# Attention scores on 32-row tiles of TensorE in place of block-diagonal queries

### What is the reference?

```python
norm = 1.0 / np.sqrt(KEY_DIM)                        # KEY_DIM = 8
Q = jnp.einsum('bsd,hdk->hbsk', q, W_query)
K = jnp.einsum('bsd,hdk->hbsk', q, W_key)
V = jnp.einsum('bsd,hdv->hbsv', q, W_val)
scores = norm * jnp.einsum('hbqk,hbnk->hbqn', Q, K)
attn = jax.nn.softmax(scores, axis=-1)
heads = jnp.einsum('hbqn,hbnv->hbqv', attn, V)
out = jnp.einsum('hbqv,hve->bqe', heads, W_out)
```

### Which lines change?

The tensor `qblk`, its zeroing and its copies are gone. The queries stay stacked, in two buffers, and a score matmul now contracts over the 32 rows of its head alone, on a row tile of the array. A step is one head i of a group with both halves of the tokens, where it was two heads with one half. The shifted scores are made by two matmuls of 256 columns per step instead of one of 512, and for head `i ^ 2`, so that the matmuls of scores and of shifted scores are issued in turn on two different groups of 32 rows. The products of a group of heads are issued in one burst of both halves instead of two bursts.

```diff
-        qs = tmp("qs", [P, HG, S], F32R)
+        qs = [tmp(f"qs{i}", [P, HG, S], F32R) for i in range(2)]
         ks = [tmp(f"ks{i}", [P, HG, S], F32R) for i in range(2)]
-        qblk = [tmp(f"qblk{i}", [P, HG, HB, S], F32R) for i in range(2)]
...
-        STEPS = [(g, t, ip) for g in range(HG) for t in range(TB) for ip in range(2)]
+        STEPS = [(g, i) for g in range(HG) for i in range(HB)]
+        SHIFTED = [(g, i ^ 2) for g, i in STEPS]
...
+        def stack_of(i):
+            return slice(i * STACK, (i + 1) * STACK)
...
-                nc.gpsimd.memset(qblk[1][:, :, :, :].bitcast(F32), 0.0).then_inc(s["zero1"], 1)
...
-                def queries(b, half, par):
-
-                    sp.wait_ge(s["qs"], 2 * b + half + 1)
-                    for i in range(HB):
-                        r = slice(i * STACK, (i + 1) * STACK)
-                        g = slice(2 * half, 2 * half + 2)
-                        sp.dma_start(qblk[par][r, g, i, :].bitcast(F32), qs[r, g, :].bitcast(F32)).then_inc(s[f"qblk{half}"], 16)
-
...
-                        sp.dma_start(qblk[par][r:r + 2, 2 * half:2 * half + 2, i, :].bitcast(F32),
+                        sp.dma_start(qs[par][r:r + 2, 2 * half:2 * half + 2, :].bitcast(F32),
                                      mt[half][2 * i:2 * i + 2, :, :]).then_inc(s[f"mblk{half}"], 16)
...
-                            nc.vector.tensor_reduce(mx[:, qt, g, 2 * ip:2 * ip + 2], ring[k % 2][:, :, :], AX.X, ALU.max).then_inc(s["max"], 1)
+                            nc.vector.tensor_reduce(mx[:, :, g, i], ring[k % 2][:, :, :], AX.X, ALU.max).then_inc(s["max"], 1)
...
-                nc.vector.memset(qblk[0][:, :, :, :].bitcast(F32), 0.0).then_inc(s["zero0"], 1)
...
-                    nc.scalar.activation(pt[:, g % 2, nt, 2 * ip:2 * ip + 2, :], st[k % 2][:, :, :], ACT.Exp,
+                    nc.scalar.activation(pt[:, g % 2, :, i, :], st[k % 2][:, :, :], ACT.Exp,
                                          scale=ATTN_SCALE).then_inc(s["pt"], 1)
...
-                    for a in range(2):
-                        last = nc.tensor.matmul(ring[k % 2][:, a, :], qblk[par][:, g, 2 * ip + a, qt * P:(qt + 1) * P],
-                                                ks[par][:, g, :], start=True, stop=True)
-                    last.then_inc(s["s_ps"], 1)
+
+                def scores(b, k, par, qt):
+
+                    g, i = STEPS[k]
+                    r = stack_of(i)
+                    return nc.tensor.matmul(ring[k % 2][:, qt, :], qs[par][r, g, qt * P:(qt + 1) * P], ks[par][r, g, :],
+                                            start=True, stop=True)
...
-                    nc.tensor.matmul(st[k % 2][:, :, :].rearrange("p a n -> p (a n)"), ks[par][:, g, nt * P:(nt + 1) * P],
-                                     qblk[par][:, g, 2 * ip:2 * ip + 2, :].rearrange("p a n -> p (a n)"),
-                                     start=True, stop=True).then_inc(s["st_ps"], 1)
...
+                def shifted(b, k, par, nt):
+
+                    g, i = SHIFTED[k]
+                    r = stack_of(i)
+                    return nc.tensor.matmul(st[k % 2][:, nt, :], ks[par][r, g, nt * P:(nt + 1) * P], qs[par][r, g, :],
+                                            start=True, stop=True)
+
+                def both(b, k, par, front, back, nxt):
+
+                    if front:
+                        scores_free(b, k, nxt)
+                    if back and SHIFTS[k]:
+                        shifted_free(b - 1, SHIFTS[k][0], SHIFTS[k][-1])
+                    for half in range(TB):
+                        if front:
+                            last = scores(b, k, par, half)
+                            if half == TB - 1:
+                                last.then_inc(s["s_ps"], 1)
+                        for n in SHIFTS[k] if back else ():
+                            last = shifted(b - 1, n, 1 - par, half)
+                            if half == TB - 1:
+                                last.then_inc(s["st_ps"], 1)
+
+                def products(b, g, par):
+
+                    pe.wait_ge(s["pt"], 16 * b + HB * (g + 1))
+                    if g in (0, HG // 2):
+                        need(pe, s["us"], 2 * b - 1 + (g > 0))
+                    for nt in range(TB):
+                        for i in range(HB):
+                            last = nc.tensor.matmul(u[stack_of(i), g, :], vaug[par][:, nt, HB * g + i, :],
+                                                    pt[:, g % 2, nt, i, :], start=(nt == 0), stop=(nt == TB - 1),
+                                                    skip_group_check=True)
                     last.then_inc(s["pv"], 1)
...
-                        if back and k >= 3 and k % 2 == 1:
-                            products(b - 1, (k - 3) // 2, 1 - par)
+                        if back and k in (5, 9, 13):
+                            products(b - 1, k // 4 - 1, 1 - par)
```

More of the change, by code:

```diff
@@ L330, in attention @@
                  ["ht_ps", "ht", "ht_hi", "ht_lo", "v_ps", "v", "qk_ps", "qk_hs", "qs", "ks", "max",
-                  "qblk0", "qblk1", "s_ps", "nm_hi", "nm", "mt_ps", "mt", "mblk0", "mblk1", "st_ps", "pt", "pv", "us", "ut_ps", "rec", "o",
-                  "ot_ps", "ots", "xo", "x1", "zero0", "zero1", "vinit", "vone"], own)
+                  "s_ps", "nm_hi", "nm", "mt_ps", "mt", "mblk0", "mblk1", "st_ps", "pt", "pv", "us", "ut_ps", "rec", "o",
+                  "ot_ps", "ots", "xo", "x1", "vinit", "vone"], own)
         later = sems("w", ["tr", "hi", "lo", "sh_ps", "sh", "sh_lo", "sq", "ss", "sn", "snm", "sr", "slot_n", "slot_ps", "se_t",
@@ L340, in attention @@
                  (T["wqkv"], "L1_attn_Wqkv"), (w1, "L1_ffn_w1")]
-        STEPS = [(g, t, ip) for g in range(HG) for t in range(TB) for ip in range(2)]
+        STEPS = [(g, i) for g in range(HG) for i in range(HB)]
+        SHIFTED = [(g, i ^ 2) for g, i in STEPS]
         HALF = len(STEPS) // 2
-        CHUNKS = HG * TB
         SHIFTS = [[], [0, 1], [], [2, 3]] + [[k] for k in range(4, 8)] + [[], [8, 9]] + [[k] for k in range(10, 16)]
@@ L422, in window @@
                     front, back, tail, nxt = parts(b, inner)
-                    if front:
-                        queries(b, 1, par)
                     if back:
@@ L427, in window @@
                     if isinstance(b, int) and b == B:
-                        sp.wait_ge(s["pv"], CHUNKS * (B - 1))
+                        sp.wait_ge(s["pv"], HG * (B - 1))
                         sp.dma_start(raw[3], A["L0_ffn_expert_up"].rearrange("(p e) i d -> (e i) p d", e=2)[:, EP // 2:EP, :]
@@ L437, in window @@
                         gates_onto(2, L1F, T["gb"])
[L438 to L441, removed]
                     if front:
@@ L448, in _ @@
                     sp.dma_start(dst[:, :], A[name]).then_inc(loads["weights"], 16)
-                sp.wait_ge(s["zero0"], 1)
-                queries(0, 0, 0)
                 sp.dma_start(T["wln"][:, :], A["L1_attn_Wln"]).then_inc(loads["rows"], 16)
@@ L469, in stack @@
                     dve.wait_ge(s["qk_hs"], 4 * b + j + 1)
-                    dst, name = ((qs, "qs"), (ks[par], "ks"))[kind]
+                    dst, name = ((qs[par], "qs"), (ks[par], "ks"))[kind]
                     g = 2 * half
                     if kind == 0:
-                        need(dve, s[f"qblk{half}"], 16 * HB * b)
                         need(dve, s["st_ps"], 16 * (b - 2) + HALF * (half + 1))
@@ L483, in values @@
                         dve.wait_ge(s["vone"], b + 1)
-                    need(dve, s["pv"], CHUNKS * (b - 1))
-                    for t in range(TB):
-                        nc.vector.tensor_copy(vaug[par][:, t, :, 0:DK], ma[:, S + t * P:S + (t + 1) * P].rearrange("p (h k) -> p h k", k=DK)).then_inc(s["v"], 1)
+                    need(dve, s["pv"], HG * (b - 1))
+                    nc.vector.tensor_copy(vaug[par][:, :, :, 0:DK].rearrange("p t h k -> p (t h) k"),
+                                          ma[:, S:2 * S].rearrange("p (t k) -> p t k", k=DK)).then_inc(s["v"], 1)
                 def output(b, t):
@@ L565, in window @@
                         dve.wait_ge(loads["weights"], 11 * 16)
-                    for k, (g, qt, ip) in enumerate(STEPS):
+                    for k, (g, i) in enumerate(STEPS):
                         if isinstance(b, int) and b == B and k in (3, 6):
@@ L630, in exponentials @@
                 def exponentials(b, k):
-                    g, nt, ip = STEPS[k]
+                    g, i = SHIFTED[k]
                     act.wait_ge(s["st_ps"], 16 * b + k + 1)
-                    if ip == 0:
-                        need(act, s["pv"], CHUNKS * b + k // 2 - 3)
-                    nc.scalar.activation(pt[:, g % 2, nt, 2 * ip:2 * ip + 2, :], st[k % 2][:, :, :], ACT.Exp,
+                    if k % HB == 0:
+                        need(act, s["pv"], HG * b + g - 1)
+                    nc.scalar.activation(pt[:, g % 2, :, i, :], st[k % 2][:, :, :], ACT.Exp,
```

(26 more changed lines are left out.)

### What does the profiler show before the change?

How to read it: one execution, slowest core, us unless ns; L and a number is a source line. 1 busy time by engine, 2 the same in 40 slices (tenths; PEclk the granted TensorE clock), 3 DMA queues, 4 the chain that set the end, 5 groups by cost and what they waited for, 6 DMA issues and landing times. The chain is left out here.

```text
span 656.5 us, 9987 instructions
## 1 busy us (share of the span) xinstructions
PE 550.2 (84%) x3306; PEld 427.3 (65%) x3306; DVE 407.9 (62%) x1098; ACT 312.8 (48%) x533; POOL 147.7 (22%) x171
## 2 busy tenths in 40 slices
PE   0567999999998867979999999877855799999995
PEld 0555566566665545867877778646654688888874
DVE  0566778777876847587687766635654355555541
ACT  1214666666666643644745654323311355445542
POOL 1240000000000003545446455621221011000100
PEclk9998999999999978999999999957955699999999
DMA  9331111101010300000000000000000000000002
GB/s 219 77 81 30 24 30 24 34 18 33 19 35 28 104 17 0 1 0 1 0 1 1 0 1 1 1 0 0 1 0 1 0 1 1 0 0 1 1 1 64
DMA packets 26014, 14.04 MB, mean 21 GB/s; under 512 B 12571, under 2 KB 24693, under 8 KB 25973
## 3 DMA queue, kind: packets, MB, share of 16 engines
q1 hardware_dynamic: 19202, 13.32, 7.9%
q10 hardware_dynamic: 6770, 0.20, 0.6%
HBM read 8.00 MB, written 1.06 MB: 14 GB/s over the span
## 5 line engine op out<-in xcount | busy, mean ns | idle before, releaser
L963 POOL TENSOR_TENSOR e_aw_lo<-e_aw,e_aw_hi 128x512 fp32r<-128x512 f32 x68 | 88.4, 1306 | 67.3 <-ACT e_aw_hi L1114 67.1
L579 DVE TENSOR_REDUCE a_mx<-a_ring 128x2 f32<-128x512 f32 x128 | 85.8, 688 | 26.8 <-PE a_ring L742 26.3
L635 ACT ACTIVATE a_pt<-a_st 128x512 f32<-128x512 f32 x128 | 70.5, 594 | 42.3 <-PE a_st L766 42.0
L742 PE MATMUL a_ring<-a_ks,a_qblk 128*128 128x256 f32 x256 | 62.7, 332 | 15.3 <-DVE a_qs L476 6.6
L1041 DVE TENSOR_TENSOR e_su<-e_sg,e_u 128x512 f32<-128x512 f32 x68 | 46.5, 684 | 38.3 <-PE e_u L1172 23.9
L1109 ACT ACTIVATE e_sg<-e_g 128x512 f32<-128x512 f32 x68 | 40.4, 594 | 53.6 <-PE e_g L1172 53.4
L742 PEld LDWEIGHTS a_ring<-a_ks,a_qblk 128*128 128x128 f32 x256 | 42.1, 200 | 36.6 <-DVE a_qs L476 13.2
L1114 ACT ACTIVATE e_aw_hi<-e_aw 128x512 fp32r<-128x512 f32 x68 | 42.4, 627 | 25.8 <-DVE e_aw L1050 24.1
L1050 DVE TENSOR_TENSOR e_aw<-e_su,e_w 128x512 f32<-128x512 f32 x64 | 44.0, 689 | 8.6 <-PE e_w L1181 1.7
L766 PE MATMUL a_st<-a_qblk,a_ks 128*128 128x512 f32 x128 | 48.2, 409 | 1.1 <-DMA a_qblk<-a_mt 1.1
L62 POOL TENSOR_TENSOR veps<-mv,eps 128x2 f32<-128x2 f32 (+1 forms) x24 | 5.6, 233 | 166.3 <-DVE mv L56 166.2
(11 more groups left out here) (318 smaller groups left out, 1283.7 us busy)
## 6 DMA issues: line engine op xcount, KB each, us to landing
a_qblk<-a_qs SPq DMA_DIRECT2D x64, 64.0 KB, 2.0
a_qblk<-a_mt SPq DMA_DIRECT2D x64, 4.0 KB
out_dram<-x SPq DMA_DIRECT2D x1, 896.0 KB, 6.1
p_wmod<-in_L_wmod_dram SPq DMA_DIRECT2D x2, 384.0 KB
wln_b<-n_L_ffn_expert_gate_dram SPq DMA_DIRECT2D x1, 512.0 KB, 10.6
raw<-n_L_ffn_expert_gate_dram SPq DMA_DIRECT2D x1, 512.0 KB, 8.3
gb<-in_L_ffn_expert_up_dram SPq DMA_DIRECT2D x1, 512.0 KB, 8.2
down<-n_L_ffn_expert_down_dram SPq DMA_DIRECT2D x1, 512.0 KB, 7.6
```

The lines of the kernel that those rows point to most:

```text
L579: nc.vector.tensor_reduce(mx[:, qt, g, 2 * ip:2 * ip + 2], ring[k % 2][:, :, :], AX.X, ALU.max).then_inc(s["max"], 1)
L635: nc.scalar.activation(pt[:, g % 2, nt, 2 * ip:2 * ip + 2, :], st[k % 2][:, :, :], ACT.Exp, scale=ATTN_SCALE).then_inc(s["pt"], 1)
L742: last = nc.tensor.matmul(ring[k % 2][:, a, :], qblk[par][:, g, 2 * ip + a, qt * P:(qt + 1) * P], ks[par][:, g, :], start=True, stop=True)
L963: nc.gpsimd.tensor_tensor(aw_lo[:, n % HL, :], aw[:, n % AW, :], aw_hi[:, n % HL, :].bitcast(F32), ALU.subtract).then_inc(s["aw_lo"], 1)
```

### What were the times without the change?

| what | before |
|---|---|
| median of 3 executions | 657.71 us (656.73 to 657.77) |
| profiled execution, own time | 658.27 us |
| its span in the profile | 656.5 us |
| TensorE busy | 550.2 us (84%) |
| VectorE busy | 407.9 us (62%) |
| ScalarE busy | 312.8 us (48%) |
| GpSimd busy | 147.7 us (22%) |
| score matmuls (L742) | 256 of 128x256, mean 332 ns |
| row maxima (L579) | 128, 85.8 us, mean 688 ns |
| shifted-score matmuls (L766) | 128 of 128x512, mean 409 ns |
| exponentials (L635) | 128, 70.5 us, mean 594 ns |
| products (L777) | 512 of 128x256, mean 391 ns |
| copies of queries by DMA | 64 of 64 KB, 2.0 us each |

### What was expected?

TensorE was taken to set the pace, with VectorE's floor about 16.5 us per window. Seven windows at -2.1 us (-15 us) and -2.9 us at the start gave about -18 us: 640 us, range 624 to 664.

### What happened to the run time?

Run time went up by 1.2%.

The changed kernel takes 665.28 us (median of 4 executions, 661.91 to 667.85) beside 657.22 us before: 1.0121 times as long, 95% interval 1.0071 to 1.017. Forecast were 640 us, so the sign was wrong. On another chip, later, it took 664.77 us beside 657.86, ratio 1.0092 (1.0059 to 1.0125). Medians here are of all executions, while ratios leave out the few that took over 1.5% longer than the fastest of the same kernel.

A forecast was written before the change was run, and what follows sets the result against it.

The forecast's parts named there:

- TensorE sets the pace of the windows: Steady window of 21.00 us: TensorE busy for 19.60, VectorE for 16.19, ScalarE for 13.80; floor about 16.5 us.
- The clock: Attention windows: granted clock of 1.00, read from one steady window of 21.00 us; the sum has no term for a change.
- The slow case: Row tiles don't overlap, 64 matmuls each wait about 0.05 us more: 3.8 us per window, +24 us, 682 us; slower 0.23.
- Tiles on two row groups overlap: Score and shifted-score matmuls on different rows and banks can overlap; perfect overlap would make a step 0.24 us.
- A step of scores and shifted scores of 0.30 us instead of 0.47: Each of 16 steps per window falls from 0.47 to 0.30 us on TensorE, saving 2.7 us per window.
- Switches of 1.8 us per window: Changes between full array and row tiles, about ten blocks per window, in and out, about 0.09 us each: +1.8 us.
- Longer bursts of products save 1.2 us per window: Four bursts instead of eight drop eight switches, -0.7 us, and fill perhaps 0.5 of 1.4 us of TensorE idling.
- Net per window: Steps, switches and bursts together: -2.1 us per window, -15 us over seven windows with both kinds of matmul.
- The start: First scores no longer wait for the queries' copy, from keys ready at 32.43 us until 35.33: -2.9 us.

### Why was the prediction wrong?

The forecast was 640 us, from 2.1 us saved in each of seven windows and 2.9 at the start; it came to 665.28 us, 1.2% slower than before. **The main cause is TensorE's clock.** With score matmuls on 32 rows and long bursts of products, TensorE stays at 1.2 GHz for longer in the first windows (until about 68 us for 51, by the starts of its matmuls) and drops back to it at the end of attention. The stretch from the last copy of values to the experts took 54.9 us instead of 43.5 (52.1 in a second trace), with a granted clock of 0.70 and then 0.50 where it had been 1.00 and 0.89. TensorE was busy for 10.3 us more there and idle for 1.1 us more, for as many columns. The two windows behind the first copy took 47.2 us instead of 43.9. Together that is 14.6 us lost, against 2.7 gained at the start and 3.5 in the windows between, with 1.2 us more lost in the rest of the program.

What shows the cause, with kernels that leave out the separation of some heads wherever more than 32 rows are contracted: the changed order with all 128 rows had a clock of 1.00 in all five steady windows, an end of 47.5 us, and took 657.28 us. With 128 rows only for the last batch's shifted scores, the end took 47.7 us and the kernel 657.49. With 32 rows but no overlap the clock fell in every steady window and the kernel took 687.06 us, although TensorE was at work as large a share of the time (21.86 of 23.25 us in one window, 20.29 of 21.67 in one on 128 rows); with 64 rows and the same switches it took 678.93 us. Full rows only in the first two windows and in the last batch's shifted scores, with products in shorter bursts, took 653.90 us, faster than before the change. The Trainium skill, "TensorE: Matmul & The Clock Gate", Part 1, says that the clock gate follows how busy TensorE has been recently. That agrees with unused full-array matmuls in the last two windows, which made the end 4.6 us shorter, but the busy share alone does not tell the two apart: it was 0.94 with 32 rows and with 128. Such matmuls are no cure everywhere: in all windows they left the kernel at 664.12 us, and beside shorter bursts, in the last window alone, they changed nothing (658.43 us for 658.52).

Step by step:

- **TensorE sets the pace of the windows: right.** With the row maxima taken over half the keys, 4 us less work for VectorE per window, windows at full clock became only 0.3 to 0.5 us shorter.
- **The clock: the step that failed.** The sum took the granted clock of 1.00 from one steady window as given for all of attention. It held in four of the five steady windows, and failed in the first two and at the end, 14.6 us. The slow case named tiles that do not overlap and weights that wait, 682 us; that was not the way it went.
- **Tiles on two row groups overlap: right.** Scores and shifted scores start within 0.01 us of each other. At full clock windows with overlap took 20.4 us, those with scores and shifted scores on the same 64 rows 22.7.
- **A step of scores and shifted scores of 0.30 us instead of 0.47: mis-sized.** An isolated step takes 0.44 us, since its second pair starts 0.22 us after the first. In runs without overlap the first gap of a step was 0.22 us too (0.21 on 128 rows) and only the later ones 0.12, so a short step pays the long gap once and never reaches the short one. The 0.47 us held only for steps that follow another at once; isolated ones took 0.55, and 0.56 on 128 rows in the new order, so the gain was 0.11 us and not 0.17. Only row-tiled steps that happen to stand side by side share the long gap: two of them, on four row groups, started their eight matmuls in two rounds, 0.22 us apart.
- **Switches of 1.8 us per window: too high.** With matmuls on 64 rows the windows were 1.0 us longer than with 128 rows at the same clock. The Trainium skill, "TensorEngine Tiling (Array Packing)", Key Properties, says that a change of tiling mode drains the engine; the trace fits that, with four transposes taking 0.58 us ahead of a row-tiled step and 0.36 us ahead of a full-array one.
- **Longer bursts of products save 1.2 us per window: 0.7 in the kernel before, nothing here.** Alone in the kernel before they gave 656.00 us (ratio 0.995) and windows of 20.7 us for 21.4; with row tiles, undoing them left the windows at 20.2 to 20.4 us and made the whole 658.52 us, since they lengthen the end.
- **Net per window: 2.1 us forecast, 1.0 measured** at full clock (20.4 for 21.4). In a chain of runs: 21.4 us before, 20.7 with the long bursts, 21.6 with the new order on 128 rows, 22.7 with 64 rows and no overlap, 20.4 with overlap on 32.
- **The start: right.** The first copy of values came 2.7 us earlier; 2.9 were forecast.

Why 32 rows hold the clock less well, and how the end's loss divides exactly between bursts and rows, stays open: each undone alone won back 6 to 7 us of 11.4, both together 9.8. What the first windows are worth in the total is not shown either: with 128 rows there too the kernel took 653.90 us, and 654.05 without.

### What carries over to other kernels?

When matmuls are made to use fewer rows of the array, read the granted clock by stage, above all where TensorE also waits: matmuls on few rows can cost the clock of their neighbours. Measure a row-tiled step between full-array work as a whole, with its switches and the long first gap, before counting on overlap; here two such steps side by side took the 0.44 us of one. And try the plain part of a change alone: here the longer bursts in the old kernel were faster by 0.5%, and the whole change was slower by 1.2%.

### What did the runs show of the hardware?

- As many matmuls of as many columns, without overlap, had the higher clock throughout five of five steady windows with 128 rows, three with 64 and none with 32 (657, 679 and 687 us in all, switches included). With 32 rows and two matmuls at a time it was four.
- Matmuls on different row groups need not start in the order of the program: issued as two scores and then two shifted scores, they started in pairs of one each, 0.01 us apart (130.40 and 130.41, then both at 130.63).
- Weight loads hide behind a running matmul on the same 32 rows: with a load of 128 columns for each, matmuls of 256 columns started 0.11 to 0.12 us apart (125.28, 125.40, 125.51), the same spacing as on the full array.
- Ahead of the first change of clock in a trace the clock column can read 1.00 while the engine runs at half: in the kernel before, these matmuls of 256 columns start 0.22 us apart, and the column has 1.00 for 25 to 44 us.

```profile
38.33 0.41 PE L721 MATMUL a_ring<-a_ht_hi,wqk_hi 128*128 128x256 f32 x1
38.55 0.41 PE L722 MATMUL a_ring<-a_ht_lo,wqk_hi 128*128 128x256 f32 x1
```
